# A graph layer on one core: load order in the first stage, bank use and one-hot compares in the window builder, weight loads of the second pass

### Which function is being tuned?

```python
xn = _layernorm(x)                                    # [6250, 256]
deg = segment_sum(ones, dst); dinv = deg ** -0.5
norm = dinv[src] * dinv[dst]
root = einsum('nf,kfg->nkg', xn, root_w)              # K = 2 stacks of 128
for t in range(3):                                    # two such convolutions
    h = einsum('nf,kfg->nkg', xn, init_w) if t == 0 else einsum('nkf,kfg->nkg', out, w)
    h = segment_sum(h[src] * norm[:, None, None], dst)
    out = relu(h + root + b)
...                                                   # linear attention, 6 experts with top 2
```

### Which lines change?

The row loads move from ScalarE's queue to SyncE's: the first part behind the edge and weight loads, the rest behind the store of the runs. GpSimd issues the loads of the first convolution's weights. In the second stage the sums get two pairs of banks, used in turn, and the groups two banks in place of four; the sum of a window is spread over groups 2 to 56 in place of 5 to 53, and waits for the `finished` of one window earlier. `rel` becomes float16 (its keys are clamped to +-4096 first), and one broadcast TENSOR_TENSOR of 392 elements takes the place of two TENSOR_SCALARs of 196. In `passes` ScalarE issues the loads that SyncE issued ahead of its piece loads, and TensorE waits for the weights at its first projection.

```diff
-        rel = sb("rel", [P, PAIRS, 2, PG])
+        rel = sb("rel", [P, PAIRS, 2, PG], F16)
...
                         sp.dma_start(w_nat[:, m, :, :], a[f"L0_mix_{name}"].rearrange("(c p) d -> p c d", p=P)).then_inc(w_in, 16)
+                    lo, hi = PARTS[0]
+                    sp.dma_start(x_all[:, lo:hi, :], a["x"][lo * P:hi * P, :].rearrange("(j p) f -> p j f", p=P)).then_inc(n_in[0], 16)
                     sp.wait_ge(e_code, 1)
                     sp.dma_start(lin_d.rearrange("(p x) -> p x", p=P), code_i).then_inc(e_lin, 16)
                     sp.wait_ge(e_lin, 16)
                     sp.dma_start(runs_d[:, :], bass.AP(lin_d.tensor, 0, [[STEP, STARTS], [1, P]])).then_inc(e_runs, 16)
+                    sp.wait_ge(e_pad, 4)
+                    for part, (lo, hi) in enumerate(PARTS):
+                        hi = min(hi, TILES - 1)
+                        if part > 0:
+                            sp.dma_start(x_all[:, lo:hi, :], a["x"][lo * P:hi * P, :].rearrange("(j p) f -> p j f", p=P)).then_inc(n_in[part], 16)
+                    sp.dma_start(x_all[0:LAST, TILES - 1, :], a["x"][(TILES - 1) * P:N, :]).then_inc(n_in[2], 16)
...
-                    for to, name in ((w_root, "root_w1"), (w_init, "init_w1")):
-                        for k in range(2):
-                            sp.dma_start(to[:, :, k, :], ...).then_inc(w_in1, 16)
...
+                            nc.gpsimd.dma_start(to[:, :, k, :], ...).then_inc(w_in1, 16)
...
-                        nc.vector.scalar_tensor_tensor(key, key, float(TILES), tile_i.bitcast(F32), ALU.mult, ALU.add).then_inc(e_rel, 1)
+                        e.then(nc.vector.scalar_tensor_tensor(key, key, float(TILES), tile_i.bitcast(F32), ALU.mult, ALU.add))
+                        nc.vector.tensor_scalar(key, key, 4096.0, -4096.0, ALU.min, ALU.max).then_inc(e_rel, 1)
...
-                    act.wait_ge(e_pad, 4)
+                    act.wait_ge(e_pad, 3)
...
-                        act.dma_start(x_all[:, lo:hi, :], a["x"][lo * P:hi * P, :].rearrange("(j p) f -> p j f", p=P)).then_inc(n_in[part], 16)
...
-        FIRST, LAST_AT = 5, 53
+        FIRST, LAST_AT = 2, PER
+        BANKS = 2
...
-        acc = [bank(f"first_sum{k}", [P, 512]) for k in range(2)]
+        acc = [[bank(f"first_sum{b}{k}", [P, 512]) for k in range(2)] for b in range(2)]
...
-                    for s in range(2):
-                        nc.vector.tensor_scalar(place[:, 2 * u % RING + s, :], iota_col[:, 0:Q4],
-                                                rel[:, :, :, :].rearrange("p q s g -> p (q s g)")[:, bass.ds(pair * (2 * PG) + gp + s * PG, 1)],
-                                                None, ALU.is_equal).then_inc(b_ready, 1)
+                    at = slice(2 * u % RING, 2 * u % RING + 2)
+                    if isinstance(g, int):
+                        nc.vector.tensor_tensor(place[:, at, :], iota_col[:, 0:Q4].unsqueeze(1).broadcast_to([P, 2, Q4]),
+                                                rel[:, pair, :, gp].unsqueeze(2).broadcast_to([P, 2, Q4]), ALU.is_equal).then_inc(b_ready, 1)
...
-                        v.then(nc.vector.tensor_tensor(one, acc[k][:, 0:WIN], dinv_w[:, :], ALU.mult))
+                        v.then(nc.vector.tensor_tensor(one, acc[b][k][:, 0:WIN], dinv_w[:, :], ALU.mult))
...
                     pe.wait_ge(b_free, g + 1)
-                    pe.wait_ge(b_ready, g * 2 + 1)
+                    pe.wait_ge(b_ready, g + 1)
...
-                            pe.wait_ge(z_hid, w + 1)
+                            pe.wait_ge(z_hid, max(w, 1) if isinstance(w, int) else w + 1)
...
-                        m = mm(acc[k][:, 0:WIN], other[:, h, half, k * P:(k + 1) * P], stage[:, b, h, :],
+                        m = mm(acc[b][k][:, 0:WIN], other[:, h, half, k * P:(k + 1) * P], stage[:, b, h, :],
...
             @block.sync
             def _(sp):
-                sp.dma_start(split[:, (PAIRS - 3) * SUB:TILES, :, :], fresh_d[:, (PAIRS - 3) * SUB:TILES, :, :]).then_inc(c_last, 16)
-                sp.dma_start(dinv_b[:, :], dinv_d.rearrange("h (o p) -> o (h p)", o=1).broadcast_to([P, NP])).then_inc(b_in, 16)
-                sp.dma_start(w_one[:, :, :], a["L0_gnn_w1"].rearrange("k f g -> f k g")).then_inc(c_in, 16)
-                sp.wait_ge(c_z, 1)
...
             @block.scalar
             def _(act):
                 act.sem_inc(r_cp, 1)
+                act.dma_start(split[:, (PAIRS - 3) * SUB:TILES, :, :], fresh_d[:, (PAIRS - 3) * SUB:TILES, :, :]).then_inc(c_last, 16)
+                act.dma_start(dinv_b[:, :], dinv_d.rearrange("h (o p) -> o (h p)", o=1).broadcast_to([P, NP])).then_inc(b_in, 16)
+                act.dma_start(w_one[:, :, :], a["L0_gnn_w1"].rearrange("k f g -> f k g")).then_inc(c_in, 16)
+                act.wait_ge(c_z, 1)
...
-                pe.wait_ge(c_w, 2)
-
                 def project(t, pair, b):
 
 
+                    if t == 0:
+                        pe.wait_ge(c_w, 2)
```

More of the change, by code:

```diff
@@ L336, in _ @@
                     sp.dma_start(runs_d[:, :], bass.AP(lin_d.tensor, 0, [[STEP, STARTS], [1, P]])).then_inc(e_runs, 16)
-                    sp.dma_start(xin.rearrange("p (b r) -> p b r", r=P), bass.AP(lin_d.tensor, 0, [[HALF, P], [HALF * P, XB], [1, P]])).then_inc(x_in, 16)
-                    for to, name in ((w_root, "root_w1"), (w_init, "init_w1")):
-                        for k in range(2):
-                            sp.dma_start(to[:, :, k, :], a[f"L0_gnn_{name}"][k].rearrange("(c f) g -> f c g", f=P)).then_inc(w_in1, 16)
-                    for k in range(2):
-                        sp.dma_start(b_one[:, k:k + 1], a["L0_gnn_b1"][k].rearrange("(g o) -> g o", o=1)).then_inc(w_in1, 16)
+                    sp.wait_ge(e_pad, 4)
[4 more added lines that the diff above has]
+                    sp.dma_start(x_all[0:LAST, TILES - 1, :], a["x"][(TILES - 1) * P:N, :]).then_inc(n_in[2], 16)
+                    sp.dma_start(xin.rearrange("p (b r) -> p b r", r=P), bass.AP(lin_d.tensor, 0, [[HALF, P], [HALF * P, XB], [1, P]])).then_inc(x_in, 16)
                     sp.wait_ge(e_idx, 3)
@@ L384, in _ @@
                     nc.gpsimd.iota(iota_f[:, :], [[1, COLS]], base=0, channel_multiplier=0, allow_small_or_imprecise_dtypes=True).then_inc(e_pool, 1)
+                    for to, name in ((w_root, "root_w1"), (w_init, "init_w1")):
+                        for k in range(2):
+                            nc.gpsimd.dma_start(to[:, :, k, :], a[f"L0_gnn_{name}"][k].rearrange("(c f) g -> f c g", f=P)).then_inc(w_in1, 16)
+                    for k in range(2):
+                        nc.gpsimd.dma_start(b_one[:, k:k + 1], a["L0_gnn_b1"][k].rearrange("(g o) -> g o", o=1)).then_inc(w_in1, 16)
                     pool.wait_ge(e_runs, 16)
@@ L841, in _ @@
                 def _(act):
-                    act.wait_ge(e_pad, 4)
+                    act.wait_ge(e_pad, 3)
                     act.dma_start(src_i[0:FULL, :], a["src"][0:FULL * ROW].rearrange("(p x) -> p x", x=ROW)).then_inc(e_src, 16)
                     act.dma_start(src_i[FULL:FULL + 1, 0:E - FULL * ROW], a["src"][FULL * ROW:E].rearrange("(p x) -> p x", p=1)).then_inc(e_src, 16)
-                    for part, (lo, hi) in enumerate(PARTS):
-                        hi = min(hi, TILES - 1)
-                        act.dma_start(x_all[:, lo:hi, :], a["x"][lo * P:hi * P, :].rearrange("(j p) f -> p j f", p=P)).then_inc(n_in[part], 16)
-                    act.dma_start(x_all[0:LAST, TILES - 1, :], a["x"][(TILES - 1) * P:N, :]).then_inc(n_in[2], 16)
                     for n in range(2):
@@ L953, in in_acc @@
         def in_acc(k):
-            return acc[k][0:64, :].rearrange("p (h d) -> p h d", h=2)
+            return acc[0][k][0:64, :].rearrange("p (h d) -> p h d", h=2)
         with nc.Block() as block:
@@ L1044, in group @@
                                             lane_two[:, bass.ds(g, 1), :].broadcast_to([P, P, 2]), ALU.is_equal)
-                    for s in range(2):
-                        nc.vector.tensor_scalar(place[:, 2 * u % RING + s, :], iota_col[:, 0:Q4],
-                                                rel[:, :, :, :].rearrange("p q s g -> p (q s g)")[:, bass.ds(pair * (2 * PG) + gp + s * PG, 1)],
-                                                None, ALU.is_equal).then_inc(b_ready, 1)
+                    at = slice(2 * u % RING, 2 * u % RING + 2)
+                    if isinstance(g, int):
+                        nc.vector.tensor_tensor(place[:, at, :], iota_col[:, 0:Q4].unsqueeze(1).broadcast_to([P, 2, Q4]),
+                                                rel[:, pair, :, gp].unsqueeze(2).broadcast_to([P, 2, Q4]), ALU.is_equal).then_inc(b_ready, 1)
+                    else:
+                        nc.vector.memset(place[:, at, :], 0.0).then_inc(b_ready, 1)
                 def finished(pair, b):
@@ L1147, in _ @@
                         mixing[at]()
-                    nc.vector.memset(rel[:, :, :, :], -1.0).then_inc(t_ln, 1)
```

(14 more changed lines are left out.)

### What does the profiler show before the change?

The page is one execution under the profiler, slowest core; times in us unless marked ns, Lnnn a source line. Parts: engine busy times, 40 slices in busy tenths (PEclk is TensorE's granted clock), DMA queues, the critical chain, the costliest instruction groups (busy, mean ns, idle before and its releaser), DMA issues. The chain is left out here.

```text
span 3724.3 us, 50747 instructions
## 1 busy us (share of the span) xinstructions
PE 3405.3 (91%) x18037; PEld 1977.2 (53%) x18038; DVE 1308.9 (35%) x4668; ACT 738.4 (20%) x1510; POOL 255.7 (7%) x271
## 2 busy tenths in 40 slices
PE   5997999999978999999999999999999997639999
PEld 2464555555544555555555555555555545426766
DVE  5846767777730211111111112121121014434443
ACT  2444555555520000000000000000000002313333
POOL 1100000000000000000000000000000001442333
PEclk9997999999998999999999999999999997769999
DMA  6211223323338999999544449988889972317775
GB/s 164 78 56 76 99 117 146 123 93 146 147 150 287 329 320 327 328 318 329 182 148 154 147 148 311 300 285 288 281 285 298 302 234 80 114 66 238 247 235 199
DMA packets 262142, 761.01 MB, mean 204 GB/s; under 512 B 26007, under 2 KB 178511, under 8 KB 259962
## 3 DMA queue, kind: packets, MB, share of 16 engines
q1 hardware_dynamic: 166724, 615.96, 47.8%
q10 hardware_dynamic: 83638, 115.58, 11.3%
q0 software_dynamic: 11648, 27.76, 2.1%
HBM read 532.00 MB, written 239.86 MB: 207 GB/s over the span
## 5 line engine op out<-in xcount | busy, mean ns | idle before, releaser
L1466 PE MATMUL acc<-ring,split 128*128 128x448 f16 x5488 | 1044.6, 353 | 27.5 <-DMA ring<-adj_d 27.5
L1466 PEld LDWEIGHTS acc<-ring,split 128*128 128x128 f16 x5488 | 537.3, 98 | 525.3 <-issue 29.9
L1466 PE MATMUL acc<-ring,other 128*128 128x448 f16 x4116 | 783.5, 352 | 0.0
L1182 PE MATMUL first_sum<-stage,other 128*128 128x448 f16 x2744 | 647.7, 359 | 3.0 <-DVE split L1059 3.0
L1466 PEld LDWEIGHTS acc<-ring,other 128*128 128x128 f16 x4116 | 402.8, 98 | 377.0 <-issue 6.0
L1517 DVE TENSOR_TENSOR tmp<-acc,dinv_b 128x448 f32<-128x448 f32 x98 | 61.0, 622 | 1278.6 <-PE acc L1466 1278.6
L1000 ACT ACTIVATE stage<-group_ps 128x392 f16<-128x392 f32 x784 | 382.3, 498 | 363.3 <-PE group_ps L1171 357.3
L1046 DVE TENSOR_SCALAR place<-iota_col,rel 128x196 f16<-128x196 f16 x1568 | 349.4, 266 | 0.0
L1182 PEld LDWEIGHTS first_sum<-stage,other 128*128 128x128 f16 x2744 | 255.6, 100 | 139.6 <-issue 12.1
L1043 DVE TENSOR_TENSOR lanes<-iota_two,lane_two 128x256 f16<-128x256 f16 x784 | 226.2, 288 | 126.7 <-PE group_ps L1171 117.7
L1167 PE MATMUL group_ps<-place,lanes 128*128 128x196 f16 x784 | 198.8, 258 | 66.6 <-DVE place L1046 51.4
(11 more groups left out here) (334 smaller groups left out, 2598.1 us busy)
## 6 DMA issues: line engine op xcount, KB each, us to landing
ring<-adj_d SPq DMA_DIRECT2D x490, 784.0 KB
adj_d<-stage SPq DMA_DIRECT2D x14, 5488.0 KB, 18.0
row_d<-blank ACTq DMA_DIRECT2D x20, 3340.5 KB
slot_weights<-pack_d SPq DMA_DIRECT2D x42, 898.0 KB, 5.2
part_d<-blank ACTq DMA_DIRECT2D x10, 3340.5 KB
slot_rows<-row_d SPq DMA_DIRECT2D x42, 393.0 KB, 5.5
rin<-root_d SPq DMA_DIRECT2D x28, 448.0 KB, 8.1
slot_base<-row_d SPq DMA_DIRECT2D x21, 393.0 KB, 6.1
```

The lines of the kernel that those rows point to most:

```text
L1182: m = mm(acc[k][:, 0:WIN], other[:, h, half, k * P:(k + 1) * P], stage[:, b, h, :], start=(h == 0 and half == 0), stop=(h == TILES - 1 and ...
L1466: m = nc.tensor.matmul(acc[b][k][:, :], src[:, h, part, k * P:(k + 1) * P], ring[:, i, r, :], start=(h == 0 and part == 0), stop=(h == TIL ...
```

### How long did it take before?

| what | before |
|---|---|
| median of 3 runs | 3723.06 us |
| profiled execution, time and span | 3726.09 us, span 3724.3 us |
| granted clock of TensorE, mean | 0.957 |
| PE busy | 3405.3 us (91%) |
| DVE busy, ACT busy | 1308.9 us (35%), 738.4 us (20%) |
| stretch 618 to 671 us (one window of the second stage): PE, DVE, ACT busy | 48.90, 38.14, 27.90 us |
| the same stretch, granted clock | 0.97 |
| start of `lanes` of one group to the next, groups back to back on VectorE (622.46 to 623.02) | 0.56 us |
| the same, groups with four sum matmuls on TensorE (612.36 to 613.28) | 0.92 us |
| stretch 300 to 352 us (first window, no sums): PE, DVE busy | 39.51, 38.99 us |
| VectorE's statistics of the second part of the rows begin | 45.89 us |
| all runs written to memory, GpSimd's gathers begin | 56.27 us |
| SyncE issues the first piece load of `passes` | 1126.92 us |

### What was expected?

TensorE was taken to limit the second stage inside a window (0.92 us a group, VectorE 0.56), but to starve at its edges. Edges -17, first window +5, second pass -13, first stage +4 gave -21 us: 3702 us, range 3688 to 3716.

### Faster or slower?

Change in run time: +0.36%.

| | before | after |
|---|---|---|
| median of 8 runs each | 3723.81 us | 3737.78 us |
| ratio, 95% interval | | 1.0036 (1.0025 to 1.0047) |
| profiled execution's span | 3724.3 us | 3735.0 us |
| DVE busy | 1308.9 us | 1393.2 us |

The change makes the kernel 13 to 14 us slower. The later runs were made on two other chips, where the kernel before takes 3763 and 3761 us (from 1200 to 3000 us, in the second pass, their traces show a mean granted clock of 0.99, where the kernels before and after had 1.00); the whole change measured again on one of them gave 1.0033 (1.0020 to 1.0045). Kernels are therefore compared by their ratio to the kernel before on the same chip, and by the lengths of stages ahead of the second pass.

A forecast was written before the change was run, and what follows sets the result against it.

The forecast's parts named there:

- the two gains that were to outweigh it: Second stage's window edges, 17 us saved, and the second pass's first piece landing earlier, 13 us less.
- stops behind the row hooks: Second stage, within windows: small stalls said to get likelier, for which the edges' gain was taken as 15 us.
- The merged compare takes 0.56 us: Second stage, VectorE: one element a cycle, 0.56 us for 392, so a group takes 0.68 us, not 0.56.
- The first window loses about 5 us: Second stage's first window, fed by VectorE: the slower merged compare was to cost about 5 us.
- The edges of the windows save 17 us: Second stage: 5.1 against 6.6 us at each of 12 edges, taken as 15 us, plus 2 for the first edge.
- The strongest way to the other side: Rows land 15 us late and VectorE starves TensorE behind hooks, 1.5 us a window: 3733 us; slower by over 0.2%: 0.05.
- stays below TensorE's pace: Second stage, inside a window: VectorE's 0.68 us a group was held to be less than TensorE's 0.92 us.
- The second pass starts 13 us earlier: Second pass: first piece issued near 1111, not 1126.92, should land near 1120, cutting TensorE's 27.46 us wait by 13.
- The first stage loses about 4 us: First stage: 2 us lost as the rows' second part stands behind the runs, and 2 more by the clamp.

### Why was the prediction wrong?

Forecast were 3702 us, 21 us faster, with a range of 3688 to 3716; measured 3737.78 us, 14 us slower.

**The main cause of the slowdown is the merged compare.** One TENSOR_TENSOR of 392 elements with its key repeated by a step of zero takes 0.559 us, where two TENSOR_SCALARs of 196 end in 0.45 us. With the two compares put back and all else as changed, the kernel takes 0.9998 of the time before (0.9989 to 1.0008) and not 1.0036; 9.3 us of the difference are found in the first window and the sums, the rest was not located. With the merged compare alone added to the kernel before, it takes 1.0064 (1.0044 to 1.0085). With each key stored twice side by side the same merged operation takes 0.356 us and the kernel 0.9987 (0.9976 to 0.9998). The forecast had this cost nearly right; it failed because neither of the two gains that were to outweigh it came, and because the compare also adds to stops behind the row hooks that the forecast put at next to nothing.

- **The merged compare takes 0.56 us: right.** 0.559 us was measured, and VectorE's 0.56 us a group became 0.68. The Trainium skill, page "VectorE: DVE Perf Modes", section "What auto-detection actually checks", gives the rule: two-operand operations run at two elements a cycle if every tensor is 16-bit with a step of +-1. The traces agree: 0.559 us with the step of zero, 0.356 us with a step of one in the innermost pair.
- **The first window loses about 5 us: right, at 3.8 us net.** It grew from 50.4 to 54.2 us, although the sums also start three groups earlier in it. With the old compares it is 49.3 us.
- **The edges of the windows save 17 us: wrong, and the largest miss.** Sums and groups together grew by 3.1 us (745.6 to 748.7 us). The edge itself did shorten as argued, from 6.6 us to 4.5 us (4.1 was forecast, from terms that add up to 4.2), and the six groups moved into the sum did cost 1.05 us (12 matmuls at 0.0875 us). The under-sized term is that of the stops behind the row hooks, the places within a window where ScalarE and VectorE also write out a projected tile of rows. Groups now come every 0.74 or 0.93 us, some 0.85 on average, and no longer every 0.93 (3.6 sum matmuls a group on average, not 4), and VectorE needs 0.12 us more for each. So TensorE's stock of one-hots runs out before the first ones behind a hook are ready. It costs 0.36 us at each of three or four hooks, some 1.3 us a window and 15.4 us in twelve; the forecast took 15 us for the edges in place of 18, which allowed 0.25 us a window. With the old compares 0.25 us a hook is still lost, which is why the spacing (54.75 us) then does not fall below that of before (54.66 us): hardly a gain is left of the longer sum even without the slow compare (with the doubled key the spacing is 54.52 us). The third term is the clock: TensorE is granted 1.2 GHz for 3.4 or 6.8 us behind an edge in both kernels, and more of that now falls on sum matmuls and less on groups that wait for VectorE. Summed over the twelve windows that costs 1.76 us a window in place of 1.51. In all -2.1 + 1.05 + 1.3 + 0.25 = +0.5 us a window, against +0.49 measured. With the old compares the same sum is -2.2 + 1.05 + 0.9 + 0.3 = +0.05 us, against +0.09 measured.
- **The strongest way to the other side named this stop** ("VectorE at 0.68 us starves TensorE behind every hook, 1.5 us a window"), at nearly the size that was measured; together with rows landing late it was to give 3733 us, and being slower by over 0.2% got a chance of 0.05. The step that failed was to hold that the compare at 0.68 us "stays below TensorE's pace" inside a window. That compares averages: it is true of the groups far from a hook, and not of those behind one, which one hook followed through the timeline at the new pace would have shown.
- **The second pass starts 13 us earlier: wrong, 0.4 us.** The pieces were issued earlier, 1.4 us after VectorE's first operation of the stage and not 16.0, but TensorE's wait is 27.12 us, where it was 27.46. The forecast let the first piece land some 9 us after its issue, and put at nothing the loads that moved. Two big ones (2.7 and 3.1 MB in packets of 21 and 25 KB), which stood ahead of the pieces on SyncE's queue, now go on ScalarE's beside them. From 1124 to 1141 us that queue moved 276 packets and 5.91 MB, SyncE's 215 packets and 0.39 MB, and the first piece landed 20.6 us after its issue. With the load of `dinv_b` held until the seventh piece is in, the wait is 18.88 us and the kernel takes 1.0007 (0.9997 to 1.0017) in place of 1.0036. The Trainium skill, page "DMA: Bandwidth & Descriptors", section "Queues, rings and completion order", says that each DMA engine takes its queues in turn, packet by packet. The counts here agree; by that rule a load moved to another queue is not out of the way.
- **The first stage loses about 4 us: near in size, not in its parts.** It lost 5.5 us, where 2 were forecast for the rows and 2 for the clamp. VectorE waits 13.7 us for the second part of the rows, whose load now stands behind the runs; with the row loads ahead again and the clamp in place the stage ends at 301.5 us, 6 us earlier and 0.6 us sooner than before the change. That speaks for the rows alone. But in the one profile with only the merged compare, its float16 keys and the clamp, where the row loads stand as before, the stage ends at 307.8 us too. So what the clamp costs stays open, and with it how far the agreement is luck.

Of the some 35 us between forecast and time, 20 lie in the sums, 13 at the start of the second pass, and the rest in the first stage and in single runs' spread.

### What carries over to other kernels?

Check the innermost step of every operand before merging two 16-bit compares: with the key repeated by a step of zero the merged one took 0.559 us, more than the 0.45 us of the two, and with the key stored twice side by side 0.356 us. Before buffers are doubled or an overlap is stretched, walk one hook through the timeline at the new, denser pace: slack that the old pace hid is what the change spends. A load moved to another queue is not out of the way of the one that matters: here the two queues moved similar numbers of packets, so the one with small packets moved few bytes. Each of two repairs, the key stored twice and the load of `dinv_b` behind the pieces, took back most or all of the slowdown by itself; no run has both.

### What did the runs show of the hardware that was not expected?

- Behind an edge TensorE was granted 1.2 GHz for 3.4 us at ten edges and 6.8 us at two in the kernel before, and the other way round where VectorE fed the next groups at 0.68 in place of 0.56 us, with TensorE idle between them; from 390 to 1060 us the mean granted clock fell from 0.96 to 0.94. It cost only 0.16 us a window, since much of the longer stretch fell on groups that waited for VectorE: a longer time at the lower clock is not a loss of half its length.
- A queue with 1.8 KB packets beside one with 21 and 25 KB packets moved 0.39 MB against 5.91 MB in the same 17 us.
